# A new order for the opening of a graph kernel: which product is made in plain fp32, which is split, and where Wv Wo lives

### What does this kernel compute?

```python
x = layernorm(x + einsum('bnf,nm->bmf', x, adj * adj) + bias)      # the mixing
z_l = x @ W_lang.T ; z_g = x @ W_grav.T ; v = x @ W_V.T
zn  = z_l / max(norm(z_l), 1e-8)
A_l = max(zn @ zn.T, 0) * not_eye
A_g = exp(-max(sq + sq.T - 2 * z_g @ z_g.T, 0) / (2 * sigma**2)) * not_eye
K   = w * rownorm(A_l * adj) + (1 - w) * rownorm(A_g * adj)
x   = layernorm(x + (K @ v) @ W_O.T)
```

### What does the change do?

The adjacency matrix and the first pair of x are loaded first and the Wv and Wo chunks after them; the bias comes in as one row and is spread to all partitions by a matmul and a copy on ScalarE. Tiles 0 and 1 of the first pair are mixed in plain fp32 from the loaded tiles (four matmuls), tiles 2 and 3 as before in fp32r passes. Whether the mixing weight has a low part is found by comparing it with its high part, ahead of making the low part. The first chunk of Wv Wo, in plain fp32, now follows the mixing; chunks 1 and 2 come ahead of the transposes and chunk 3 behind them. Wv Wo is split straight from its PSUM banks. Normalizing the first pair is shared by ScalarE (tiles 0, 1) and VectorE (tiles 2, 3). GpSimd makes the low parts of chunks 1 and 2 and of the whole second pair of x. The doubling of W_lang and W_grav is gone, with the constants that depended on it adapted. The high part of W_lang is made by ScalarE and its low part by VectorE, by chunk, and the first projection waits for them by chunk. The gates' small steps come last.

```diff
...
-WARM_UPS = 7
+WARM_UPS = (7, 1)
...
-wv_s, wo_s, wvo_raw = zl_t, zg_t, y0
+wv_s, wo_s = zl_t, zg_t
...
-MIX = ((0, 1, 2, 3), (4, 5, 6, 7))
-HT = ((0, 1, 2, 3), (4, 5, 6, 7))
-WVO, LO_SUM = (4, 5, 6, 7), 3
+MIX = ((4, 5, 6, 7), (4, 5, 6, 7))
+HT = ((4, 5, 6, 7), (4, 5, 6, 7))
+WVO, INEXACT, BIAS = (0, 1, 2, 3), 2, 3
...
     def load_wvo(v):
-        sp.dma_start(wv_raw[:, v], w_v_c[:, v]).then_inc(wvo_loaded[v], 16)
-        sp.dma_start(wo_raw[:, v], w_o_c[:, v]).then_inc(wvo_loaded[v], 16)
-    load_wvo(0)
+        sp.dma_start(wv_raw[:, v], w_v_c[:, v]).then_inc(wv_loaded[v], 16)
+        sp.dma_start(wo_raw[:, v], w_o_c[:, v]).then_inc(wo_loaded[v], 16)
+    def load_x0(t):
+        sp.dma_start(x_raw[:, t], x_pairs[0][:, t]).then_inc(x0_loaded[t], 16)
     sp.dma_start(mask[:], adj.rearrange("(j p) m -> p j m", p=P)).then_inc(adj_loaded, 16)
-    for t in range(T):
-        sp.dma_start(x_raw[:, t], x_pairs[0][:, t]).then_inc(x0_loaded[t], 16)
-    load_wvo(1)
-    sp.dma_start(bias_b[:], bias.broadcast_to([P, D])).then_inc(bias_loaded, 16)
+    load_x0(0)
+    sp.dma_start(bias_row[0:1, :], bias).then_inc(bias_loaded, 16)
+    for t in range(1, T):
+        load_x0(t)
+    for v in range(C):
+        load_wvo(v)
+    for b in range(PAIR):
+        if b == 0:
+            sp.wait_ge(mix_ready, J)
+        else:
+            sp.wait_ge(x0_split, J)
+        sp.dma_start(x_raw[:, tiles_of(b)], x_pairs[1][:, tiles_of(b)]).then_inc(x1_loaded[b], 16)
+    for half in range(2):
+        sp.dma_start(wl_raw[:, 2 * half:2 * half + 2], w_lang_c[:, 2 * half:2 * half + 2]).then_inc(wl_loaded[half], 16)
+    for half in range(2):
+        sp.dma_start(wg_raw[half], w_grav_c[:, 2 * half:2 * half + 2]).then_inc(wg_loaded[half], 16)
     sp.dma_start(scal[:, 0:1], gate.broadcast_to([P, 1])).then_inc(gates_loaded, 16)
     sp.dma_start(scal[:, 1:2], log_sigma.broadcast_to([P, 1])).then_inc(gates_loaded, 16)
-    for v in range(2, C):
-        load_wvo(v)
-    sp.wait_ge(x0_split_even, PAIR)
-    sp.wait_ge(x0_split_odd, PAIR)
-    for b in range(PAIR):
-        sp.dma_start(x_raw[:, tiles_of(b)], x_pairs[1][:, tiles_of(b)]).then_inc(x1_loaded[b], 16)
-    sp.dma_start(wl_raw[:], w_lang_c).then_inc(wl_loaded, 16)
-    for half in range(2):
-        sp.dma_start(wg_raw[half], w_grav_c[:, 2 * half:2 * half + 2]).then_inc(wg_loaded, 16)
...
-    for t in (0, 2):
-        pool.wait_ge(x0_hi, t + 1)
-        lo(x_s[1][:, t], x_raw[:, t], x_s[0][:, t]).then_inc(x0_split_even, 1)
+    nc.gpsimd.memset(minus_half[:], -0.5)
+    nc.gpsimd.memset(sig[:], 1.0)
+    for v in (1, 2):
+        pool.wait_ge(wvo_in_hi, 2 * v - 1)
+        lo(wv_s[1][:, v], wv_raw[:, v], wv_s[0][:, v]).then_inc(wv_lo[v], 1)
+        pool.wait_ge(wvo_in_hi, 2 * v)
+        lo(wo_s[1][:, v], wo_raw[:, v], wo_s[0][:, v]).then_inc(wo_lo[v], 1)
+    norm_factors(0, 0, 0, T)
+    for b in range(PAIR):
+        pool.wait_ge(x1_hi, b + 1)
+        lo(x_s[1][:, tiles_of(b)], x_raw[:, tiles_of(b)], x_s[0][:, tiles_of(b)]).then_inc(x1_split, 1)
     pool.wait_ge(mix_made, 1)
     nc.gpsimd.affine_select(out=mask[:], in_=mask[:], compare_op=ALU.not_equal, fill=0.0, base=0,
                             pattern=[[P, J], [-1, N]], channel_multiplier=1).then_inc(mask_made, 1)
-    pool.wait_ge(wvo_in_hi, 3)
-    lo(wv_s[1][:, 2], wv_raw[:, 2], wv_s[0][:, 2]).then_inc(wv_lo[2], 1)
-    pool.wait_ge(wvo_in_hi, 4)
-    lo(wo_s[1][:, 2], wo_raw[:, 2], wo_s[0][:, 2]).then_inc(wo_lo[2], 1)
-    norm_factors(0, 0, 0, 2)
-    pool.wait_ge(wvo_in_hi, 5)
-    lo(wv_s[1][:, 3], wv_raw[:, 3], wv_s[0][:, 3]).then_inc(wv_lo[3], 1)
-    norm_factors(0, 1, 2, T)
-    pool.wait_ge(x1_hi, 1)
-    lo(x_s[1][:, tiles_of(0)], x_raw[:, tiles_of(0)], x_s[0][:, tiles_of(0)]).then_inc(x1_split, 1)
     for half in range(2):
         pool.wait_ge(wg_hi, half + 1)
         cs = slice(2 * half, 2 * half + 2)
         lo(wg_s[1][:, cs], wg_raw[half], wg_s[0][:, cs]).then_inc(wg_split, 1)
-    for c in range(C):
-        pool.wait_ge(wvo_hi, c + 1)
-        lo(wvo_s[1][:, c], wvo_raw[:, c], wvo_s[0][:, c]).then_inc(wvo_split, 1)
-    norm_factors(0, 2, T, 2 * T)
+    norm_factors(0, 1, T, 2 * T)
...
+    def wvo_hi_of(c):
+        act.wait_ge(wvo_ready, c + 1)
+        hi(wvo_s[0][:, c], bank[WVO[c]][:]).then_inc(wvo_hi, 1)
...
-    for t in range(T):
+    act.wait_ge(bias_spread, 1)
+    nc.scalar.copy(bias_b[:], bank[BIAS][:]).then_inc(bias_made, 1)
+    for t in (2, 3):
         act.wait_ge(x0_loaded[t], 16)
         hi(x_s[0][:, t], x_raw[:, t]).then_inc(x0_hi, 1)
     for v in range(1, C):
-        act.wait_ge(wvo_loaded[v], 32)
+        act.wait_ge(wv_loaded[v], 16)
         hi(wv_s[0][:, v], wv_raw[:, v]).then_inc(wvo_in_hi, 1)
+        act.wait_ge(wo_loaded[v], 16)
         hi(wo_s[0][:, v], wo_raw[:, v]).then_inc(wvo_in_hi, 1)
+    for t in (0, 1):
+        normalize(0, 1, 0, t, h[0], mixed).then_inc(h_ready, 1)
+    for b in range(PAIR):
+        if b:
+            act.wait_ge(mix_ready, T)
+        act.wait_ge(x1_loaded[b], 16)
+        hi(x_s[0][:, tiles_of(b)], x_raw[:, tiles_of(b)]).then_inc(x1_hi, 1)
+    ht_his(0)
+    for half in range(2):
+        cs = slice(2 * half, 2 * half + 2)
+        act.wait_ge(wl_loaded[half], 16)
+        hi(wl_s[0][:, cs], wl_raw[:, cs]).then_inc(wl_hi, 1)
+        if half == 0:
+            wvo_hi_of(0)
+    for c in range(1, C):
+        wvo_hi_of(c)
+    for half in range(2):
+        act.wait_ge(wg_loaded[half], 16)
+        hi(wg_s[0][:, 2 * half:2 * half + 2], wg_raw[half]).then_inc(wg_hi, 1)
     act.wait_ge(gates_loaded, 32)
     nc.scalar.activation(scal[:, 2:3], scal[:, 0:1], ACT.Exp, scale=-1.0).then_inc(gates_exp, 1)
     nc.scalar.activation(scal[:, 3:4], scal[:, 1:2], ACT.Exp).then_inc(gates_exp, 1)
-    act.wait_ge(mix_ready, T)
-    for b in range(PAIR):
-        act.wait_ge(x1_loaded[b], 16)
-        hi(x_s[0][:, tiles_of(b)], x_raw[:, tiles_of(b)]).then_inc(x1_hi, 1)
-    for t in (0, 1):
-        normalize(0, 1, 0, t, h[0], mixed).then_inc(h_ready, 1)
-    for t in (2, 3):
-        normalize(0, 2, 0, t, h[0], mixed).then_inc(h_ready, 1)
-    for c in range(C):
-        act.wait_ge(wvo_ready, c + 1)
-        act.wait_ge(wv_lo[C - 1], 1)
-        nc.scalar.copy(wvo_raw[:, c], bank[WVO[c]][:]).then_inc(wvo_saved, 1)
-    ht_his(0)
-    act.wait_ge(wg_loaded, 32)
-    for half in range(2):
-        nc.scalar.activation(wg_raw[half], wg_raw[half], ACT.Identity, scale=2.0).then_inc(wg_doubled, 1)
-    for half in range(2):
-        act.wait_ge(wg_doubled, half + 1)
-        hi(wg_s[0][:, 2 * half:2 * half + 2], wg_raw[half]).then_inc(wg_hi, 1)
-    for c in range(C):
-        act.wait_ge(wvo_saved, c + 1)
-        hi(wvo_s[0][:, c], wvo_raw[:, c]).then_inc(wvo_hi, 1)
     for e in range(C):
         z_hi(0, e, zl_t, ZL, zl_ready, zl_hi)
-    act.wait_ge(wl_split, 1)
+    act.wait_ge(wl_split, C)
     for t in range(T):
-        normalize(0, 3, 1, t, h[1], mixed).then_inc(h_ready, 1)
+        normalize(0, 2, 1, t, h[1], mixed).then_inc(h_ready, 1)
...
+    def wl_lo(c):
+        dve.wait_ge(wl_hi, c // 2 + 1)
+        lo(wl_s[1][:, c], wl_raw[:, c], wl_s[0][:, c]).then_inc(wl_split, 1)
+    def wvo_lo(c):
+        dve.wait_ge(wvo_hi, c + 1)
+        lo(wvo_s[1][:, c], bank[WVO[c]][:], wvo_s[0][:, c]).then_inc(wvo_split, 1)
...
-    lo(mix_s[1][:], mix_w[:], mix_s[0][:]).then_inc(mix_made, 1)
-    dve.wait_ge(mix_made, 4)
-    nc.vector.tensor_reduce(mix_lo_max[:], mix_s[1][:].bitcast(F32), op=ALU.max, axis=AX_X,
-                            apply_absolute_value=True).then_inc(mix_lo_top, 1)
-    x0_lo(1)
-    dve.wait_ge(mix_lo_summed, 1)
-    nc.vector.reduce_sum(mix_lo_sum[:], bank[LO_SUM][:, 0:J], axis=AX_X).then_inc(mix_lo_known, 1)
+    nc.vector.scalar_tensor_tensor(mix_differs, mix_w[:], 1.0, mix_s[0][:].bitcast(F32), ALU.mult, ALU.not_equal,
+                                   accum_out=mix_inexact[:]).then_inc(mix_counted, 1)
+    dve.wait_ge(mix_summed, 1)
+    nc.vector.tensor_copy(mix_inexact_all[:], bank[INEXACT][:, 0:1]).then_inc(mix_known, 1)
+    x0_lo(2)
     x0_lo(3)
-    dve.wait_ge(wvo_in_hi, 1)
-    lo(wv_s[1][:, 1], wv_raw[:, 1], wv_s[0][:, 1]).then_inc(wv_lo[1], 1)
-    dve.wait_ge(wvo_in_hi, 2)
-    lo(wo_s[1][:, 1], wo_raw[:, 1], wo_s[0][:, 1]).then_inc(wo_lo[1], 1)
-    dve.wait_ge(bias_loaded, 16)
+    lo(mix_s[1][:], mix_w[:], mix_s[0][:]).then_inc(mix_lo_made, 1)
+    dve.wait_ge(bias_made, 1)
     mix_outs(0)
-    dve.wait_ge(wvo_in_hi, 6)
-    lo(wo_s[1][:, 3], wo_raw[:, 3], wo_s[0][:, 3]).then_inc(wo_lo[3], 1)
-    dve.wait_ge(x1_hi, 2)
-    lo(x_s[1][:, tiles_of(1)], x_raw[:, tiles_of(1)], x_s[0][:, tiles_of(1)]).then_inc(x1_split, 1)
-    dve.wait_ge(wl_loaded, 16)
-    nc.vector.tensor_scalar(wl_s[0][:], wl_raw[:], 2.0, None, ALU.mult).then_inc(wl_hi, 1)
-    dve.wait_ge(wl_hi, 1)
-    nc.vector.scalar_tensor_tensor(wl_s[1][:], wl_raw[:], 2.0, wl_s[0][:].bitcast(F32), ALU.mult,
```

(167 more changed lines are left out.)

### What does the profiler show before the change?

The page is one execution under the profiler, slowest core; times in us unless marked ns, Lnnn a source line. Parts: engine busy times, 40 slices in busy tenths (PEclk is TensorE's granted clock), DMA queues, the critical chain, the costliest instruction groups (busy, mean ns, idle before and its releaser), DMA issues.

```text
span 154.4 us, 1801 instructions; the slowest of 8 cores (139.3 to 154.4 us)
## 1 busy us (share of the span) xinstructions
PE 142.5 (92%) x668; PEld 121.5 (79%) x668; DVE 86.6 (56%) x189; ACT 60.6 (39%) x104; POOL 39.8 (26%) x55
## 2 busy tenths in 40 slices
PE   7829996899999999999999999999999999999950
PEld 7316884888888889998888888888999888888950
DVE  0396998999411222362326167116245789678582
ACT  3152665997119211341233241126125321538520
POOL 2071789319980000200060000000003060013511
PEclk9996999699888888888888888888888888888885
DMA  4896999100000000000000000000000000000193
GB/s 137 220 302 206 250 345 250 61 0 2 0 0 2 4 0 0 0 0 0 0 4 0 0 0 0 0 0 4 0 0 0 0 6 0 2 0 0 51 353 140
DMA packets 5161, 9.03 MB, mean 58 GB/s; under 512 B 672, under 2 KB 928, under 8 KB 5152
## 3 DMA queue, kind: packets, MB, share of 16 engines
q1 hardware_dynamic: 5152, 8.92, 18.9%
HBM read 6.82 MB, written 2.10 MB: 58 GB/s over the span
## 4 chain that ended last, share of the span: by engine, by line
PE 78%; POOL 6%; DMA 5%; SPq 4%; DVE 2%; issue 1%; ACT 1%; POOLq 0%; ACTq 0%
PE bank L770 67%; DMA aff<-w_o_t 5%; PE bank L854 4%; PE bank L820 3%; PE bank L801 3%; POOL zl_t_lo L262 2%; POOL ln_rstd L271 2%; SPq L234 1%; SPq L228 1%; POOL ln_nmr L273 1%; POOL zg_t_lo L262 1%; SPq L229 1%; PE bank L848 1%; DVE last_stats L613 1%; ACT h L343 1%
## 5 line engine op out<-in xcount | busy, mean ns | idle before, releaser
L279 POOL TENSOR_TENSOR r_l<-guarded,minus_half 128x4 f32<-128x4 f32 x2 | 2.0, 1006 | 54.4 <-DVE guarded L541 54.4
L488 DVE SCALAR_TENSOR_TENSOR zg_t_lo<-zg_t_hi,bank 128x512 fp32r<-128x512 f32 x8 | 5.5, 688 | 18.1 <-ACT zg_t_hi L354 18.1
L485 DVE TENSOR_TENSOR v_lo<-bank,v_hi 128x512 fp32r<-128x512 f32 (+1 forms) x9 | 5.7, 629 | 13.2 <-ACT v_hi L338 13.2
L338 ACT ACTIVATE v_hi<-bank 128x512 fp32r<-128x512 f32 (+1 forms) x9 | 5.0, 550 | 19.9 <-PE bank L770 19.9
L488 DVE SCALAR_TENSOR_TENSOR zl_t_lo<-zl_t_hi,bank 128x512 fp32r<-128x512 f32 x8 | 5.5, 684 | 12.4 <-ACT zl_t_hi L354 12.4
L354 ACT ACTIVATE zl_t_hi<-bank 128x512 fp32r<-128x512 f32 x8 | 4.8, 598 | 16.6 <-PE bank L770 16.6
L354 ACT ACTIVATE zg_t_hi<-bank 128x512 fp32r<-128x512 f32 x8 | 4.8, 595 | 16.1 <-PE bank L770 16.1
L770 PE MATMUL bank<-zg_t_hi 128*128 128x256 f32 x32 | 8.7, 306 | 0.0
L770 PE MATMUL bank<-zl_t_lo,zl_t_hi 128*128 128x256 f32 x32 | 8.6, 304 | 0.0
L770 PE MATMUL bank<-zg_t_lo,zg_t_hi 128*128 128x256 f32 x32 | 8.6, 305 | 0.0
L770 PE MATMUL bank<-zl_t_hi 128*128 128x256 f32 x32 | 8.6, 304 | 0.0
(11 more groups left out here) (153 smaller groups left out, 425.0 us busy)
## 6 DMA issues: line engine op xcount, KB each, us to landing
y<-w_v SPq DMA_DIRECT2D x4, 256.0 KB, 7.1
aff<-w_o_t SPq DMA_DIRECT2D x4, 256.0 KB, 7.6
x_raw<-x SPq DMA_DIRECT2D x4, 256.0 KB, 6.0
x_raw<-x SPq DMA_DIRECT2D x2, 512.0 KB, 8.0
h<-w_lang_t SPq DMA_DIRECT2D x1, 1024.0 KB, 10.8
out<-y SPq DMA_DIRECT2D x1, 1024.0 KB, 4.8
out<-mixed SPq DMA_DIRECT2D x4, 256.0 KB, 3.0
k_nm<-w_grav_t SPq DMA_DIRECT2D x1, 512.0 KB, 12.6
```

Source lines behind the costliest of these rows:

```text
L338: return nc.scalar.activation(dst, src, ACT.Identity)
L485: return nc.vector.tensor_tensor(dst, src, hi_part.bitcast(F32), ALU.subtract)
L488: return nc.vector.scalar_tensor_tensor(dst, hi_part.bitcast(F32), -2.0, double, ALU.mult, ALU.add)
```

### How long did it take before?

| what | value |
|---|---|
| device time, three runs | 142.41, 144.76 and 156.47 us (median 144.76 us) |
| profiled execution: span of its cores | 139.3 to 154.4 us |
| profiled execution: span of core 3 | 139.3 us, mean granted TensorE clock 0.986 |
| TensorE busy on core 3, 0 to 33 us, by stretches | 3.87 + 2.83 + 3.75 + 5.00 + 5.00 + 4.51 + 2.27 us |
| TensorE busy on core 3, 33 to 50 us | 16.77 of 17 us |
| TensorE busy on core 3, 60 to 140 us | 73.51 us |
| HBM read, written | 6.82 MB, 2.10 MB |

### Did it help?

Change in run time: +2.2%.

The changed kernel takes 145.39 us (four runs, 145.10 to 145.82 us) against 142.41 and 142.32 us for the kernel before: 1.022 times its time, 95% interval 1.018 to 1.026. It is slower by about 2%, where 140.8 us was forecast. Runs in which some cores were held at a clearly lower granted clock are left out throughout, which leaves a single run for some experiments.

A forecast was written before the change was run, and what follows sets the result against it. TensorE was to bound most of the opening; its steps summed to a first projection at about 31.5 us instead of 33.2, about 1.7 us saved, giving 140.8 us from 142.41, range 138.6 to 143.4 us.

The forecast's parts named there:

- The adjacency matrix, loaded first, lands near 4.5 us: Opening loads: adj lands near 4.5 us instead of 6.7, plain mixing of two tiles can start near 7 us.
- Four plain matmuls cost 4.4 us: Plain mixing of two tiles on TensorE: 4.4 us, priced from three matmuls that took 3.34 us.
- The other tiles are mixed by about 13.4 us: Opening on TensorE: mixing ends by about 13.4 us, before near 18; first Wv Wo chunk to 17.8, chunks 1 and 2 to 23.2.
- TensorE itself bounds most of the opening: Opening up to the first projection: TensorE should set its length, where waits for adj and W_lang's split set it before.
- First projection at about 31.5 us: End of the opening: transposes to 25.2, chunk 3 to 27.9, second mixing 3.7 us, so about 31.5 us instead of 33.23.
- GpSimd's low parts of x come just in time, near 28 us: Second pair of x: all low parts on GpSimd, 2.4 us for each half, ending near 28 us.
- The added plain work eats most of the recovered idle time: TensorE in the opening: 4.4 us of plain mixing replaces 1.8 us of passes, using most of the idle time recovered.
- Nothing later changes by much: After the start of the first projection: little change in time was expected.
- The strongest way to the other side: Opening: late GpSimd halves and VectorE's longer list delay the W_lang and Wv Wo splits; projection at 34.5 us, kernel 143.7 us.

### Why was the prediction wrong?

The forecast was 140.8 us with a range of 138.6 to 143.4 us, and 145.4 us was measured, slower than the kernel before where a gain was forecast. The main cause: the new opening puts a matmul of one row, which spreads the bias, between TensorE's warm-ups and the plain fp32 mixing. On six of eight cores TensorE is then still at the lower of its two rates when the mixing begins, and four plain matmuls take up to 6.14 us instead of 3.44 us. VectorE waits for the end of that mixing before it makes its low parts, so on these cores they run into GpSimd's, and from their start to the first sum it takes 4.0 to 4.9 us instead of 1.8 us. With the bias matmul moved behind the mixing and nothing left out, the kernel took 140.4 us, 2.3% less than the kernel before; in the traced execution with a matmul of 128 rows in its place no core mixed at the low rate.

The low rate by itself does not take the kernel beyond the forecast range. With a one-row matmul in the old place but no wait for the bias and no collision, it took 142.0 us. With the bias matmul in place and VectorE's low parts made ahead of its wait, it took 141.8 us, although TensorE was as slow as before. Both were measured later than the 145.4 us, and each was 0.99 times the kernel before as measured beside it.

Point by point:

- *The adjacency matrix, loaded first, lands near 4.5 us, so the mixing can start near 7 us.* Right for the load: VectorE begins to square it at 3.6 to 4.0 us on the four cores looked at. The mixing starts at 5.8 to 8.3 us; the late ones had waited up to 1.2 us for the 2 KB of bias to land.
- *Four plain matmuls cost 4.4 us.* This is the step that failed first. The price came from three plain matmuls of the kernel before, as if a plain matmul had one price. It has two, 0.86 us at full rate and about 1.7 us at the low one, and those three were a mixture of both: the clock record of that core turns to full at 5.53 us, among them. At full rate four take 3.44 us; on the slow cores they took 4.86 to 6.14 us. The sum had no term that asked at which rate the mixing would run. It had room for the error of a mean, not for eight cores of which the slowest counts.
- *The other tiles are mixed by about 13.4 us and the chunks of Wv Wo follow.* On the fast core 2 the chunks start at 11.8 us, on core 0 at 18.1 us. The miss begins in the step before and is made worse by a term that the sum did not have: VectorE makes its low parts behind a wait for the end of the plain mixing. When that end comes late they fall together with GpSimd's low parts of Wv and Wo. With the low parts made ahead of the wait, the first projection of the slowest core started at 33.8 us instead of 37.8 us.
- *TensorE itself bounds most of the opening.* Missed on the slow cores. From the end of the count on core 0 (14.7 us) to 35.0 us the chain of waits runs over VectorE's low parts and sums, the norm factors, the normalizing and the low parts of the second pair, with no TensorE work in it. On every core the first projection follows VectorE's first sum by 18.8 to 19.1 us.
- *First projection at about 31.5 us.* The two cores at full rate reach it at 30.2 and 30.6 us, the other six at 35.1 to 37.8 us. That these two come near it is partly luck, as two errors work against each other: on core 2 the chunks start 1.6 us earlier than forecast, and from there the way to the projection takes 18.8 us instead of 18.1 us, with waits of 0.84 us for the normalized tiles and 0.41 us for the low parts of x that were not in the sum.
- *GpSimd's low parts of x come just in time, near 28 us.* They end at 27.1 and 27.5 us on the two fast cores, but at 34.7 us on core 0. TensorE waits 0.4 us for them on each of these, so they come last.
- *The added plain work eats most of the recovered idle time.* Too pessimistic at full rate, where four plain matmuls take 3.44 us instead of 4.4 us; all of that work is in the run that took 140.4 us.
- *Nothing later changes by much.* Right: from the first projection to the end 105.9 us, before 106.1 us.
- *The strongest way to the other side, a first projection at 34.5 us through GpSimd's and VectorE's longer lists, 143.7 us.* The place was partly right, the cause and size were not: those lists began late because TensorE was slow, and the time was 1.7 us above even this.

At VectorE's first sum the slowest core is 7.5 us behind the fast core 2. Of these, 3.7 us are TensorE's rate, 2.5 us the collision of VectorE and GpSimd that the delay brings, and 1.3 us the wait for the bias.

What stays open: why the cores differ (two of eight mix at full rate here, four of eight by their spans in another execution). The two cores at full rate did not come to it behind the one-row matmul but had it by then: their first clock records lie at 4.39 and 4.80 us, and the bias matmul began at 4.40 and 4.39 us. Where it had not come by then, it came at 10.0 us or later. The Trainium skill, "TensorE: Matmul & The Clock Gate", section "What's actually happening", has the array start throttled until activity releases it, with a moment of release that varies from run to run as its window runs freely. The runs agree as far as they go: the same instructions at the same times (bias matmul at 4.39 us on cores 2 and 3) led to both rates. What a long wait does was not tried by itself. In the run with the bias matmul moved, two cores waited 1.14 and 1.16 us ahead of the mixing; one then mixed at full rate and one did not. Nor was a kernel tried with both mends at once, the bias matmul moved and VectorE's low parts ahead of its wait.

### What carries over to other kernels?

Price matmuls placed early at both rates, and read each price from records whose rate is known; a granted clock of 1.00 ahead of the first clock record of a trace is no such knowledge. Here it paid to keep small helper matmuls behind the first heavy products; work of full rows in the same place did no harm to the rate. Where each core can fall to either side, forecast the slowest of eight. And before a wait is called free because its engine is idle, look at what the engine does next and who will be running by then.

### What did the runs show of the hardware that was not expected?

- A plain fp32 matmul of one row by 512 columns, placed behind 3.3 us of warm-ups, took 2.07 us on six of eight cores, and TensorE stayed at 1.2 GHz for up to 6 us of full-row work behind it. With 128 rows by 512 columns in its place full rate was there by the mixing on all eight cores of the traced execution.
- A core that was at full rate from 4.18 us lost it again at 7.60 us, after a wait of 1.27 us and the one-row matmul, and had it back at 11.01 us (the run with VectorE's low parts ahead of its wait).
- The granted clock in the rows reads 1.00 ahead of the first clock record, up to 13.69 us, although the durations are twice those at full rate.
- VectorE's subtraction of two SBUF tiles of 128 by 512 went from 0.6 us to 1.3 to 1.7 us, and GpSimd's from 1.29 to 1.73 us, while both ran.
